# A state-space block and feed-forward layer on 8 cores: head taken by quarters of x, the last two halves' work in a new order, scale and residual taken into the down product

**Trace summary.** How to read it: one execution, slowest core, us unless ns; L and a number is a source line. 1 busy time by engine, 2 the same in 40 slices (tenths; PEclk the granted TensorE clock), 3 DMA queues, 4 the chain that set the end, 5 groups by cost and what they waited for, 6 DMA issues and landing times.

```text
span 768.5 us, 12116 instructions; the slowest of 8 cores (765.9 to 768.5 us)
## 1 busy us (share of the span) xinstructions
PE 747.0 (97%) x4374; PEld 644.1 (84%) x4374; DVE 516.5 (67%) x764; ACT 501.6 (65%) x807; POOL 452.6 (59%) x323
## 2 busy tenths in 40 slices
PE   6999999999999999999999999999999999998996
PEld 5778888888888888888888889888888888887884
DVE  2598767567766767567765776676765877669723
ACT  4857668485757667584848567584939567595540
POOL 2234768477754857576844866675936776657500
PEclk9999999999999999999999999999999999999998
DMA  7413042423152143424242133224242224115930
GB/s 196 139 43 99 14 124 83 124 83 98 55 164 63 44 116 91 115 83 119 71 141 69 45 95 121 84 83 124 83 124 79 63 66 141 53 31 144 324 133 14
DMA packets 36571, 75.69 MB, mean 98 GB/s; under 512 B 4512, under 2 KB 5024, under 8 KB 36512
## 3 DMA queue, kind: packets, MB, share of 16 engines
q1 hardware_dynamic: 36512, 74.92, 33.7%
HBM read 74.57 MB, written 0.33 MB: 97 GB/s over the span
## 4 chain that ended last, share of the span: by engine, by line
PE 81%; issue 6%; DVE 5%; ACT 5%; DMA 2%; SPq 1%; POOLq 0%; POOL 0%; DVEq 0%; ACTq 0%
PE proj L1237 47%; PE misc L1237 15%; PE turn L1358 7%; PE misc L1379 3%; DVE conv L954 2%; PE turn L1356 2%; PE misc L1408 2%; DMA w_raw<-in_w 2%; PE misc L1410 2%; PE misc L1409 2%; ACT decay L748 1%; PE misc L1329 1%; PE misc L1387 1%; ACT h_hi L673 1%; ACT conv L706 1%
## 5 line engine op out<-in xcount | busy, mean ns | idle before, releaser
L954 DVE SCALAR_TENSOR_TENSOR conv<-proj,par,conv 128x1023 f32<-128x1023 f32 (+2 forms) x216 | 276.7, 1281 | 106.7 <-ACT conv L706 101.6
L1237 PE MATMUL proj<-h_hi,w_hi 128*128 128x512 f32 x584 | 235.3, 403 | 1.1 <-DVE conv L954 0.9
L532 POOL TENSOR_TENSOR w_lo<-w_raw,w_hi 128x512 fp32r<-128x512 f32 x72 | 100.0, 1388 | 230.4 <-ACT w_hi L657 230.4
L1237 PE MATMUL proj<-h_hi,w_lo 128*128 128x512 f32 x584 | 230.9, 395 | 0.0
L1237 PE MATMUL proj<-h_lo,w_hi 128*128 128x512 f32 x584 | 230.6, 395 | 0.0
L706 ACT ACTIVATE conv<-proj,par 128x1024 f32<-128x1024 f32 x72 | 86.7, 1205 | 118.2 <-PE proj L1237 118.2
L553 POOL TENSOR_TENSOR hs_lo<-hs_f,hs_hi 128x896 fp32r<-128x896 f32 x63 | 134.7, 2138 | 3.7 <-ACT hs_hi L740 3.7
L1237 PEld LDWEIGHTS proj<-h_hi,w_lo 128*128 128x128 f32 x584 | 109.6, 188 | 26.4
L1237 PEld LDWEIGHTS proj<-h_hi,w_hi 128*128 128x128 f32 x584 | 109.7, 188 | 24.4 <-issue 1.7
L1237 PEld LDWEIGHTS proj<-h_lo,w_hi 128*128 128x128 f32 x584 | 109.9, 188 | 22.1
L712 ACT ACTIVATE conv<-conv 128x1024 f32<-128x1024 f32 x72 | 76.3, 1060 | 71.5 <-DVE conv L954 71.3
(11 more groups left out here) (188 smaller groups left out, 1134.5 us busy)
## 6 DMA issues: line engine op xcount, KB each, us to landing
w_raw<-in_w SPq DMA_DIRECT2D x72, 256.0 KB, 4.8
g_raw<-in_w SPq DMA_DIRECT2D x64, 256.0 KB, 4.9
wo_raw<-out_w SPq DMA_DIRECT2D x60, 256.0 KB, 2.8
f_raw<-w_ffn SPq DMA_DIRECT2D x11, 768.0 KB, 12.7
decay<-cs_rows SPq DMA_DIRECT2D x16, 512.0 KB, 6.8
xs<-x SPq DMA_DIRECT2D x4, 512.0 KB, 8.1
w_c<-in_w SPq DMA_DIRECT2D x8, 256.0 KB, 4.8
w_raw<-out_w SPq DMA_DIRECT2D x4, 256.0 KB, 6.4
```

Of the source, the lines that this page charges most:

```text
L532: nc.gpsimd.tensor_tensor(flat(w_lo[:, n % SPLIT_SLOTS, :, :]), w_raw[:, n % RAW_SLOTS, :], flat(w_hi[:, n % SPLIT_SLOTS, :, :]).bitcast(F ...
L954: nc.vector.scalar_tensor_tensor(dst[:, back:], src[:, 0:TOKENS - back], tap_col(g, ct, TAPS - 1 - back), dst[:, back:], ALU.mult, ALU.add)\
L1237: ins = nc.tensor.matmul(out_ap, lhs[a](i), rhs[b](i), start=j == 0, stop=j == len(products) - 1)
```

**Timings so far.**

- time, median of 3: 770.2 us (769.68 to 772.04)
- profiled execution: 770.22 us, span 768.5 us on the slowest core
- spans of the eight cores: 765.9 to 768.5 us
- TensorE busy: 747.0 us (97%), 4374 products
- VectorE, ScalarE, GpSimd busy: 516.5, 501.6, 452.6 us
- TensorE busy from 0 to 10, 10 to 20, 20 to 30 us: 6.57, 5.74, 9.08 us
- TensorE busy from 100 to 690 us: 590.00 us
- TensorE busy from 690 to 705, 705 to 715, 715 to 725 us: 13.92, 7.45, 8.86 us
- granted clock from 705 to 715 us: 0.83 of full

**Reference program.**

```python
# 1024 tokens, 512 features; 128 heads of 64, 8 groups, state 128, 4 taps, chunks of 128
def attn(x):
    h = x * rsqrt(mean(x * x) + EPS) * norm_w
    proj = h @ in_proj_w.T                       # gate 8192 | hid 8192, B 1024, C 1024 | dt 128
    hBC = silu(causal_conv(hBC, conv_w, conv_b))
    dt = softplus(dt + dt_bias);  A = -exp(A_log)
    y = ssd_scan(hid * dt, A * dt, B, C) + Dp * hid     # within a chunk, and from the chunks before
    yg = y * silu(gate)
    y = yg * rsqrt(mean over the group's 1024 channels of yg * yg + EPS) * gnorm_w
    return x + y @ out_proj_w.T
def ffn(x):                                      # int weights, hidden 1376
    g = (x @ w_gate.T) * s_gate;  u = (x @ w_up.T) * s_up
    return ((silu(g) * u) @ w_down.T) * s_down
x = layernorm(x + attn(x))
out = layernorm(x + ffn(x))
```

**Change tried.** Head: the mean squares, roots and norms go by quarters of x (two chunks) in place of halves. Loads of x, tile 0, the dt weights and tile 1 are issued in a new order, with the small broadcast loads behind them. The first half of tile 0 is projected right after the first half's transposes, each product waiting for its own part of `h_hi` and `h_lo`; the dt products come after the second half's transposes. `h_own` is made after `h_hi`. The constant products fall from 18 and 7 to 10 and 5.

The last two halves: the low parts of the last gate go to GpSimd, the gate of half 14 goes into the middle of tile 70, that of half 15 behind the last turn, and the output product of half 13 behind the turn of tile 70. The order on ScalarE, VectorE and GpSimd follows this; the last gate and two raw output tiles lie in the decay buffer.

End: the down weights are multiplied by `s_down` as they are converted, the accumulator starts from an identity product with the normed `acc`, and the second norm reads it there. Five conversions of up weights go between the two last additions to `acc`.

```diff
-IDLE_START, IDLE_HALF, IDLE_NORM, IDLE_TURN = 18, 7, 18, 4
+IDLE_START, IDLE_PAIR, IDLE_NORM = 10, 5, 18
...
-    return jobs + [("diag", H1)] * (k == N_TILES - 2)
+    return jobs + [("gate", H1), ("diag", H1)] * (k == N_TILES - 2)
...
-    jobs += [("gate", H1)] * (k == N_TILES - 2)
...
-    return jobs + [("out", h) for h in half_at(k, 8)]
+    return jobs + [("out", h) for h in half_at(k, 8) if h < H1 - 1]
...
-LAST_JOBS = [("turn", N_TILES - 2), ("prefix", PAIRS - 3), ("gate", H2), ("turn", N_TILES - 1), ("prefix", PAIRS - 2),
+LAST_JOBS = [("turn", N_TILES - 2), ("prefix", PAIRS - 3), ("out", H1 - 1), ("turn", N_TILES - 1), ("gate", H2), ("prefix", PAIRS - 2),
              ("yt", H1), ("diag", H2), ("prefix", PAIRS - 1), ("last_yt", 0), ("out", H1), ("last_yt", 1), ("out", H2)]
...
-        last_gate = out_half
+        last_gate = decay[:, 0, 0:512]
...
+            load_x(0)
+            load_x(1)
+            sp.dma_start(norm_w_cols, norm_w).then_inc(norm_loaded, 16)
+            load_x(2)
             load_tile(0)
+            load_x(3)
+            sp.dma_start(dtw_raw, in_w[DT_ROW, :, :]).then_inc(dtw_loaded, 16)
+            load_tile(1)
+            sp.dma_start(dt_bias_col, dt_bias).then_inc(small_loaded, 16)
+            sp.dma_start(a_row[:, :], a_log.partition_broadcast(P)).then_inc(small_loaded, 16)
+            sp.dma_start(d_row[:, :], d_heads.partition_broadcast(P)).then_inc(small_loaded, 16)
...
+            for i in range(3):
+                root_x(i)
             split_lo(0)
+            root_x(3)
...
-            gate_lo(4 * H2)
-            gate_lo(4 * H2 + 1)
+            for t in range(4 * H2, 4 * H2 + 4):
+                gate_lo(t)
             hidden_lo(N_HID - 3)
...
+            for i in range(3):
+                squares(i)
+            split_hi(0)
+            act.wait_ge(norm_loaded, 16)
+            for j in range(K_TILES):
+                norm_hi(j)
+            squares(3)
             act.wait_ge(dtw_loaded, 16)
             nc.scalar.activation(flat(w_hi[:, dtw_slot, :, :]), dtw_raw, ACT.Copy).then_inc(dtw_hi, 1)
+            for j in range(K_TILES, 2 * K_TILES):
+                norm_hi(j)
+            split_hi(1)
+            for t in range(K_TILES):
+                act.wait_ge(hlo_ready, K_TILES + t + 1)
+                nc.scalar.activation(h_own[:, t, :], x_bank[t][:, HALF - C_COLS:], ACT.Copy,
+                                     scale=norm_w_cols[:, t:t + 1]).then_inc(own_ready, 1)
+            act.wait_ge(small_loaded, 48)
...
-                if k == N_TILES - 1:
-                    add_group(GROUPS - 2)
-                    for q in (2, 3):
-                        gate_low(q)
+                if k == N_TILES - 3:
+                    low_part(H1 - 1)
+                    from_prefix(PAIRS - 4)
...
+            add_out(H1 - 1)
             m = N_HID - 1
...
+            add_group(GROUPS - 2)
+            from_prefix(PAIRS - 2)
             low_part(H1)
-            from_prefix(PAIRS - 2)
             within_chunk(H2)
...
-            int_weights(1, range(F_IN_H), fup_ready)
...
             nc.vector.scalar_tensor_tensor(acc[:, :], small_bank("out", H1), rstd_col, acc[:, :], ALU.mult, ALU.add).then_inc(last_acc_ready, 1)
+            int_weights(1, range(F_IN_H), fup_ready)
...
-                int_weights(2, [i], fdown_ready)
+                dve.wait_ge(f_loaded[i], 16)
+                w = f_raw[:, i, 2, :]
+                nc.vector.tensor_tensor(w.bitcast(F32), w, s_down_b[:, :], ALU.mult).then_inc(fdown_ready, 1)
...
-            nc.vector.tensor_tensor(z[:, :], misc_bank[0][:, :], s_down_b[:, :], ALU.mult).then_inc(ln_step, 1)
-            dve.wait_ge(ln_step, 3)
-            nc.vector.tensor_tensor(z[:, :], z[:, :], acc[:, :], ALU.add).then_inc(ln_step, 1)
-            dve.wait_ge(ln_step, 4)
-            norm_stats(z[:, :], 2)
-            normed(z[:, :], z[:, :], 1, res_ready)
+            norm_stats(misc_bank[0][:, :], 1)
+            normed(z[:, :], misc_bank[0][:, :], 1, res_ready)
...
+            turn_x(0)
+            keep_clock(IDLE_PAIR)
+            turn_x(1)
+            project(0, 0)
+            turn_x(2)
+            turn_x(3)
+            pe.wait_ge(dtw_lo, 1)
+            project_dt(0)
+            project_dt(1)
+
             for k in range(N_TILES):
-                project(k, 0)
+                if k:
+                    project(k, 0)
...
-            keep_clock(IDLE_TURN)
+            nc.tensor.matmul(misc_bank[0][:, :], ident[:, :], acc[:, :], start=True, stop=False, skip_group_check=True)
```

More of the change, by code:

```diff
@@ L136 @@
 MISC_JOBS = [j for k in range(N_TILES) for j in mid_jobs(k) + end_jobs(k) if j[0] != "turn"]
-MISC_JOBS += [j for j in LAST_JOBS if j[0] in ("prefix", "yt")]
+MISC_JOBS += [j for j in LAST_JOBS if j[0] in ("prefix", "yt") or j == ("out", H1 - 1)]
 def build(nc, x, valid, norm_w, in_w, params, dt_bias, a_log, d_heads, out_w, w_ffn, s_ffn, s_down, out):
@@ L254, in build @@
         x_loaded = [sem(f"x_loaded{i}") for i in range(4)]
+        norm_loaded = sem("norm_loaded")
         small_loaded = sem("small_loaded")
@@ L379, in out_raw @@
         def out_raw(t):
+            if t < 4 * H1 + 2:
+                return wo_raw[:, t % WO_RAW_SLOTS, :], wo_loaded[t % WO_RAW_SLOTS], 16 * (t // WO_RAW_SLOTS + 1)
             if t < 4 * H2:
-                return wo_raw[:, t % WO_RAW_SLOTS, :], wo_loaded[t % WO_RAW_SLOTS], 16 * (t // WO_RAW_SLOTS + 1)
+                return decay[:, 1, t % 2 * 512:t % 2 * 512 + 512], wo_loaded[t % WO_RAW_SLOTS], 16 * (t // WO_RAW_SLOTS + 1)
             slot = t - 4 * H2
@@ L408, in _, with load_x @@
             x_v = x.rearrange("(c p) d -> p c d", p=P)
-            for i in range(4):
+            def load_x(i):
                 sp.dma_start(xs[:, 2 * i:2 * i + 2, :], x_v[:, 2 * i:2 * i + 2, :]).then_inc(x_loaded[i], 16)
[L411 to L415, removed]
             def load_tile(n):
@@ L437, in load_out_tile @@
                     sp.wait_ge(wlo_ready, N_TILES)
+                elif t >= 4 * H1 + 2:
+                    sp.wait_ge(mix_ready, HALVES)
                 elif t >= WO_RAW_SLOTS:
@@ L447, in load_cs @@
                              cs_rows[h * HALF_HEADS:(h + 1) * HALF_HEADS, :].partition_broadcast(P)).then_inc(cs_loaded[h % 2], 16)
+            load_x(0)
+            load_x(1)
+            sp.dma_start(norm_w_cols, norm_w).then_inc(norm_loaded, 16)
+            load_x(2)
             load_tile(0)
+            load_x(3)
[4 more added lines that the diff above has]
+            sp.dma_start(d_row[:, :], d_heads.partition_broadcast(P)).then_inc(small_loaded, 16)
             sp.dma_start(par[:, :, :], params).then_inc(par_loaded, 16)
             sp.dma_start(valid_cols, valid.partition_broadcast(P)).then_inc(valid_loaded, 16)
-            load_tile(1)
             load_tile(2)
@@ L514, in _, with root_x @@
                                     base=-1, pattern=[[-1, P]], channel_multiplier=1).then_inc(consts_ready, 1)
-            for hf in range(2):
-                part = slice(4 * hf, 4 * hf + 4)
-                pool.wait_ge(xms_ready, hf + 1)
+            def root_x(i):
+                part = slice(2 * i, 2 * i + 2)
+                pool.wait_ge(xms_ready, i + 1)
                 nc.gpsimd.tensor_tensor(rstd_x[:, part], sum_sq[:, part], minus_halves[:, part], ALU.pow).then_inc(xrstd_ready, 1)
-            pool.wait_ge(dtw_hi, 1)
-            nc.gpsimd.tensor_tensor(flat(w_lo[:, dtw_slot, :, :]), dtw_raw, flat(w_hi[:, dtw_slot, :, :]).bitcast(F32),
-                                    ALU.subtract).then_inc(dtw_lo, 1)
             def split_lo(n):
@@ L534, in split_lo @@
                   .then_inc(wlo_ready, 1)
+            for i in range(3):
+                root_x(i)
             split_lo(0)
+            root_x(3)
+            pool.wait_ge(dtw_hi, 1)
+            nc.gpsimd.tensor_tensor(flat(w_lo[:, dtw_slot, :, :]), dtw_raw, flat(w_hi[:, dtw_slot, :, :]).bitcast(F32),
+                                    ALU.subtract).then_inc(dtw_lo, 1)
             split_lo(1)
@@ L596, in _ @@
                     suffix_sums()
+                if k == N_TILES - 3:
+                    gate_lo(4 * H1 + 2)
+                    gate_lo(4 * H1 + 3)
                 for m in hid_at(k, 3):
@@ L604, in _ @@
                         gate_lo(4 * h + 1)
-                if k == N_TILES - 3:
-                    for t in range(4 * H1, 4 * H1 + 4):
-                        gate_lo(t)
                 for lag in (5, 6):
@@ L616, in _ @@
                 for h in half_at(k, 9):
-                    if h % 2:
+                    if h % 2 and h < H1 - 1:
                         root(h // 2)
-            gate_lo(4 * H2)
-            gate_lo(4 * H2 + 1)
+                if k == N_TILES - 4:
+                    gate_lo(4 * H1)
+                    gate_lo(4 * H1 + 1)
+            for t in range(4 * H2, 4 * H2 + 4):
+                gate_lo(t)
             hidden_lo(N_HID - 3)
-            split_out_lo(4 * H1)
```

(144 more changed lines are left out.)

**Effect.** Change in run time: -0.55%.

| | before | after |
|---|---|---|
| time, median of 5 runs each, side by side | 771.4 us | 767.25 us |
| ratio | | 0.9945, 95% interval 0.9925 to 0.9965 |
| profiled execution | 770.22 us | 766.57 us |
| span of the slowest core | 768.5 us (core 5) | 764.8 us (core 6) |
| spans of the eight cores | 765.9 to 768.5 us | 758.8 to 764.8 us |

A forecast was written before the change was run, and what follows sets the result against it. TensorE never idles from 100 to 690 us, so the stream's late start and losses after it count. Head 3.2, tail 4, conversions 0.7 and end 1.4 sum to 9.3 us, 760.9 us; predicted 761.0 us, range 757.0 to 765.5.

The forecast's parts named there:

- Head: Kernel start, before tile 0's taps: second dt product ends 3.4 us earlier, TensorE waits some 2 us; 3.2 us taken.
- Tail: Last two halves: TensorE waits 4.8 us for gate low parts, hidden weights, last prefix; 4 us taken, clock included.
- The conversions moved between the last additions: VectorE's conversions of up weights, placed between the last additions to `acc`: gives 0.7 us.
- The end: Last chain of the kernel: two additions of 0.69 us leave it, 1.4 us.
- The rival that was named: Four gate parts on GpSimd hold last prefixes longer, clock low longer, dt chain unmoved: about 774 us; slower 0.05.

**Why the prediction missed: near on the head and the end, wrong on what the earlier tail would run into.**

The main cause: on the slowest core the change brought the work ahead of the first layer norm forward by 5.8 us, but the feed-forward weights that VectorE converts there were loaded hardly any earlier: the issue of the first five loads moved by 0.5 us, the landing of the fifth by 0.7 us (724.5 to 723.8 us). On four of eight cores VectorE stood 1.4 to 2.3 us for the fifth load, with the last addition to `acc` behind it in the list. TensorE stood 1.5 to 2.4 us for the normed `acc`, and on the slowest core its clock then fell. With the conversions moved behind the norm, and nothing else changed, the kernel took 762.9 us (ratio 0.9907) where the change took 767.25 us (0.9945); with the conversions in place but a third fewer bytes ahead of the fifth load, 763.1 us (0.9910). Two edits that take away that wait by different means each give the 0.35 to 0.4% back. The intervals of the ratios touch (0.9925 to 0.9965 with the change, 0.9886 to 0.9928 and 0.9895 to 0.9925 with the edits), and the traces say where the difference comes from: the wait is gone from every core, and the slowest core's span is 760.8 and 761.7 us in place of 764.8 us.

- **Head, forecast 3.2 us: near in size, with a slip in the reason.** The forecast sized it by the shift of the softplus chain, which stands ahead of the first tap; before, what released that tap was not the chain but the products of tile 0. On the slowest cores ScalarE's second dt step came 2.35 us earlier, and a wait of 0.66 us for the products of tile 0 went as well; the first tap came 3.10 us earlier. That this is so near to 3.2 us is luck in part, as the slowest core before had the latest first tap of all, at 35.02 us: the mean of the eight cores moved by 2.4 us, from 33.4 to 31.0 us. From tile 20 to tile 67 the shift on the slowest cores stays at 3.08 us, so nothing was lost in the stream. The head alone gave 0.32% (767.93 against 770.12 us).
- **Tail, forecast 4 us of 4.8 us of waits and the low clock together: 2.7 us.** The waits were not taken away, they changed hands. Up to the last output product TensorE stood 5.0 us before: 1.1 us for the gate's low parts, 2.6 us for the hidden weights behind them, 1.1 us for the last prefix, and 0.2 us for GpSimd. With the change it stood 4.0 us: 0.9 us for hidden weights, 0.6 us for ScalarE's SiLU, 1.1 us for the low parts of y, 1.2 us for the gated y, and 0.2 us for GpSimd. Of these, 1.9 us fall between 669 and 682 us, in the stretch from 100 to 690 us of which the forecast said that the change leaves it alone; the longest, 1.1 us, is ahead of the gate of half 14, which the change moved. The other 1.7 us is clock, by estimate: before, the granted clock was 0.95 from 705 to 710 us and 0.71 from 710 to 715 us, and it is 1.00 now, which makes 5 x 0.05 + 5 x 0.29 = 1.7 us. Low parts of the gate on GpSimd did no harm: four took 5.04 us there, and the gate's product waited for none of them.
- **The conversions moved between the last additions, forecast +0.7 us: this is the step that failed.** The forecast took the conversions as work, and saw their order; it put the wait for the weights that they read at nothing, without asking when these land, and so carried the gain of head and tail through to the norm in full. From the last output product to the normed `acc` the slowest core took 4.32 us before and 6.20 us after, a loss of 1.88 us. As work they were priced about right: on the four cores where the weights had landed, the same stretch took 3.8 us, 0.5 us less than before. With the conversions out of that stretch it took 2.97 us. The trace before had a sign of it: on its core 6 the fifth load landed at 725.3 us, just as the fifth conversion began.
- **The fall of the clock at the feed-forward layer, not in the forecast at all: 1.45 us on the slowest core.** After 2.39 us without a product the granted clock was 0.83 from 725 to 735 us, with 0.50 of full from 728.5 to 731 us, the lower of its two levels (1.2 and 2.4 GHz); the first 32 feed-forward products took 5.06 us (3.84 us before) and the product that starts the accumulator 1.38 us (1.02 us at full clock on another core). Core 4 stood as long (2.4 us), kept its full clock and ended 1.6 us ahead of the slowest, so the fall didn't follow every such wait.
- **The end, forecast 1.4 us: near.** Two operations of 0.69 us each left the chain (the forecast called both additions; one is the multiplication by `s_down`), and from the last down products to the normed output it is 1.44 us shorter; the last operation takes 0.81 us in place of 0.55 us, reading the accumulator directly, so 1.2 us remain.
- **The rival that was named, that four gate parts on GpSimd would hold the last prefixes, didn't happen.** It looked at an engine that got more work, not at a load whose start was put back against its consumer.

Sum on the slowest cores: 3.10 + 2.68 - 1.88 - 1.45 + 1.44 - 0.26 = 3.63 us, against 3.7 us between the spans. Of the 5.7 us that are missing from the forecast's 9.3 us, 4.0 us lie with the conversions and the fall of the clock behind them, and 1.3 us with the tail. The parts timed alone, 0.32% each for the head and for the rest, add to 0.64%; together they gave 0.55%, with intervals that overlap.

Why one core of a pair: in the changed kernel's trace the four that wait (1, 2, 4, 6) are those whose head was late, with the first tap of tile 0 at 31.6 to 32.5 us, where the others have it at 30.0 to 30.1 us. Lateness against the neighbour seems to count, more than lateness in itself: with the tail and the end changed and the old head, core 7 waited with its first tap at 33.41 us (its neighbour's was at 32.52 us), and core 0 didn't with its own at 36.75 us (its neighbour's was at 37.00 us). The late core also gets its load more slowly: with the change, from the first issue to the fifth landing it is 17.4 us on core 6 and 14.0 us on core 7. That the neighbour's load slows it is what this and the rates below suggest; no run kept a neighbour quiet, so it stays open.

**What to carry to other kernels.**

When work is brought forward, look for every load that it consumes and ask what releases that load; a load that moves less than its consumer can turn from hidden to binding, and a forecast that only adds up removed waits doesn't see it. A conversion of data for the next stage doesn't belong ahead of the last addition of this one, in a list that runs in order, unless its load is sure to have landed. Look for new waits also in a stretch that the change seems to leave alone. Read the spans of all cores: a gap that opens between neighbours is a hint at something that they share.

**What the runs showed of the hardware.**

The rate of the feed-forward weight load differs between the two cores of a pair, in a way that suggests that they share what feeds it. Each core's times are counted from its own first instruction, so lines of two cores need not be on one clock. Cores 7 and 6 in the changed kernel (stretches of the window view: length, busy time of PE, PEld, DVE, ACT and POOL with instruction counts, granted clock, DMA share, GB/s); first core 7, whose loads were issued from 704.45 us:

```profile
706.00:708.00 2.00, 2.00 (x21) 2.00 (x20) 0.42 (x1) 1.85 (x6) 2.00 (x2) 1.00 0.87 341
708.00:710.00 2.00, 2.00 (x19) 2.00 (x19) 1.46 (x5) 2.00 (x7) 2.00 (x3) 1.00 1.03 423
710.00:713.00 3.00, 1.77 (x16) 1.60 (x16) 2.83 (x5) 1.13 (x3) 3.00 (x3) 1.00 1.03 363
713.00:716.00 3.00, 3.00 (x16) 2.47 (x16) 2.86 (x4) 1.22 (x4) 3.00 (x3) 1.00 1.00 289
```

then core 6, issued from 706.43 us:

```profile
708.00:710.00 2.00, 2.00 (x20) 2.00 (x20) 0.42 (x1) 1.84 (x6) 2.00 (x2) 1.00 0.61 160
710.00:713.00 3.00, 3.00 (x28) 3.00 (x28) 2.45 (x6) 3.00 (x8) 3.00 (x4) 1.00 1.03 283
713.00:716.00 3.00, 1.77 (x11) 1.43 (x10) 2.83 (x5) 0.73 (x3) 3.00 (x3) 1.00 0.99 292
```

Core 7 moved 423 GB/s from 708 to 710 us, when core 6's loads were only starting by its own list, and 289 GB/s from 713 to 716 us; core 6 had no such fast stretch at the start of its loads, and moved 283 to 292 GB/s from 710 to 716 us. That fits a head start of 2 us deciding which core waits, which is argued from these rates and not shown. The Trainium skill, in HBM Reference under Specifications (TRN2), says that the two cores of a domain share its bandwidth: about 425 GB/s for a core that streams alone and about 358 GB/s each when both do. If the neighbours here are such a pair, core 7's 423 GB/s is near the first figure, and the 289 and 292 GB/s of cores 7 and 6 from 713 to 716 us are less than the second.

The start of the stream isn't the same on all cores either: the first tap of tile 0 began between 32.3 and 35.0 us on the eight cores before, 30.0 to 32.5 us with the change, and 32.5 to 37.0 us in the run with the tail and the end alone, though all cores run one program on inputs of one shape. A gain of 3 us in a head is no larger than that spread, and the slowest core sets the time.
